# Moving all arithmetic off GpSimd in a fused attention and mixture-of-experts kernel

## What was changed

- GpSimd keeps only the setup and the scatters, with one tiny product ahead of each group of scatters.
- The modulation of the second norm moves to ScalarE, which applies scale and bias as it empties the transposed rows from PSUM. TensorE transposes them back, and ScalarE copies the result into the rows to be scattered.
- ScalarE squares the attention output straight from PSUM. VectorE multiplies it with the output gate, also from PSUM.
- The row gate ga is multiplied into Wo for each batch (256 columns) instead of into the projected rows. The residual sum is then one VectorE operation from PSUM.
- VectorE takes the two query products.
- W1 is loaded at once and split into high and low parts by VectorE in the setup, two experts at a time, in place of one expert a turn through a staging tile, ScalarE and GpSimd.
- gb is broadcast by TensorE into two PSUM banks at the end, and VectorE finishes all eight batches.
- The orders of the pieces on the engines are changed to fit.

```diff
+            sp.dma_start(W1[:, :, 1, :].bitcast(F32), w1T).then_inc(s["w1_in"], 16)
...
+            sp.wait_ge(s["gb_ps"], 1)
             yv = y_dram.rearrange("(b p n) d -> p b (n d)", p=P, b=B)
...
# GpSimd
-            def keys(b, u):
-                nc.gpsimd.tensor_tensor(QE[:], Q[:], ExpQ[:, 0, :], ALU.mult).then_inc(s["qe"], 1)
-            def queries_start(b, u):
-                nc.gpsimd.tensor_tensor(QS[:], Q[:], ExpB[:], ALU.mult).then_inc(s["qs"], 1)
-            def low_parts(b, u):
-                nc.gpsimd.tensor_tensor(W1[:, b, 1, :], Stage[:, 0, :], W1[:, b, 0, :].bitcast(F32), ALU.subtract).then_inc(s["w_lo"], 1)
...
-            pipeline(pool, (
-                "p1_keys+1 p1_starts+1 p2_project+0 p3_scatter-1 p2_weights+1 p3_rows+0 "
-                "p2_outgate+1"),
+            pipeline(pool, "p3_scatter-1", "0-1 p3_scatter:6 2-5 p3_scatter:7 6-15", early, p3_scatter=scatter)
...
# ScalarE
+                wait(act, "at_ps", b)
+                nc.scalar.activation(Sq[:, 2 * half:2 * half + 2, :], psO[:].rearrange("p (c v) -> p c v", c=2),
+                                     ACT.Square).then_inc(s["sq"], 1)
...
-                nc.scalar.copy(H2T, psT[:]).then_inc(s["h2T"], 1)
+                nc.scalar.activation(H2T[:], psT[:], ACT.Identity, scale=Cols[:, 3, bass.ds(b, 1)],
+                                     bias=Cols[:, 2, bass.ds(b, 1)]).then_inc(s["h2T"], 1)
+            def rows_back(b, u):
+                wait(act, "back_ps", b + 1)
+                wait(act, f"scat{u}", (b - u) * (16 * TOP * C // 2))
+                h2 = bank_back(b)[:].rearrange("p (o c d) -> p o c d", o=1, c=C).to_broadcast([P, TOP, C, D])
+                nc.scalar.copy(HR[u][:, :, :, 0:D], h2).then_inc(s["row_h"], 1)
+                nc.scalar.copy(HR[u][:, :, :, D:D + 1].rearrange("p k c o -> p k (c o)").bitcast(I32), Place[:, b, :, :]).then_inc(s["row_id"], 1)
...
# VectorE
+            def low_parts(n):
+                dve.wait_ge(s["w1_in"], 16)
+                e = slice(2 * n, 2 * n + 2)
+                v.tensor_copy(W1[:, e, 0, :], W1[:, e, 1, :].bitcast(F32)).then_inc(s["w_lo"], 1)
+                dve.wait_ge(s["w_lo"], 2 * n + 1)
+                v.tensor_tensor(W1[:, e, 1, :], W1[:, e, 1, :].bitcast(F32), W1[:, e, 0, :].bitcast(F32), ALU.subtract).then_inc(s["w_lo"], 1)
...
+            def output_gate(b, u, half):
+                wait(dve, "sq", 2 * b + half + 1)
+                wait(dve, "vg", C * b + C)
+                wait(dve, "oT_ps", 2 * b)
+                c = slice(2 * half, 2 * half + 2)
+                v.tensor_tensor(O[:, c, :], psO[:].rearrange("p (c v) -> p c v", c=2), Sg[u][:, c, :], ALU.mult).then_inc(s["o_sb"], 1)
...
+            def gated_wo(b, u):
+                wait(dve, "wo_fin", 1)
+                wait(dve, "rows_ps", b + 1)
+                wait(dve, "at_ps", b)
+                v.tensor_tensor(WoB[:], Wo[:], psT[:, 0:D].rearrange("p (o d) -> p o d", o=1).to_broadcast([P, 2, D]),
+                                ALU.mult).then_inc(s["wo_b"], 1)
             def project(b, u):
                 wait(dve, "at_ps", b + 1)
-                v.tensor_tensor(At, psO[:].rearrange("p (c d) -> p c d", c=C), Rows[u][:, 0:1, :].to_broadcast([P, C, D]),
-                                ALU.mult).then_inc(s["at_g"], 1)
+                v.tensor_tensor(X[:, b, :, :], psO[:].rearrange("p (c d) -> p c d", c=C), X[:, b, :, :], ALU.add).then_inc(s["x2"], 1)
...
+                v.tensor_tensor(QE[:], Q[:], ExpQ[:, 0, :], ALU.mult).then_inc(s["qe"], 1)
...
+                v.tensor_tensor(QS[:], Q[:], ExpB[:], ALU.mult).then_inc(s["qs"], 1)
...
# TensorE
+            def rows_back(b, u):
+                wait(pe, "s_tmp", 2 * b + 3 if bank_back(b) is psD else 0)
+                wait(pe, "lg", b + 1 if bank_back(b) is psT else 0)
+                for c in range(C):
+                    ins = nc.tensor.transpose(bank_back(b)[:, c * P:(c + 1) * P], H2T[:, c * P:(c + 1) * P], Id[:])
+                ins.then_inc(s["back_ps"], 1)
...
             run_blocks(pe, step)
+            pe.wait_ge(s["pick_all"], 1)
+            for b in range(B):
+                ins = mm(bank_gb(b), PickAll[:, b, :], RowsAll[:, 1, :], start=True, stop=True)
+            ins.then_inc(s["gb_ps"], 1)
```

More of the change, by code:

```diff
@@ L45 @@
 TURNS = (LATE - 2) // TURN
-POOL_OUT = (1, 5)
-DVE_OUT = tuple(b for b in range(B) if b not in POOL_OUT)
 START = 1
@@ L116, in build_program @@
         PickB = sa("PickB", [B, P])
-        RowsAll = Wmod[0:B, 0:4 * D].rearrange("b (j d) -> b j d", j=4)
-        Cols = sa("Cols", [P, 2, B])
-        Rows = [sa(f"Rows{u}", [P, 4, D]) for u in range(2)]
+        RowsAll = Wmod[0:B, 0:2 * D].rearrange("b (j d) -> b j d", j=2)
+        Cols = sa("Cols", [P, 4, B])
+        WoB = sa("WoB", [P, 2, D])
         St6 = sa("St6", [P, 2, C, 6])
@@ L126, in build_program @@
         HT = sa("HT", [P, T])
-        H2T = Xh[:].rearrange("p c d -> p (c d)")
+        H2T = sa("H2T", [P, T])
         Q, K = sa("Q", [P, T]), sa("K", [P, C, P])
@@ L193, in slot_free, with bank_gb, bank_back @@
                 wait(eng, f"ysc{r}", (turn - EB // TURN + 1) * (16 * BH))
+        def bank_gb(b):
+            return (pjA, pjB)[b // 4][:, b % 4 * D:(b % 4 + 1) * D]
+        def bank_back(b):
+            return psT if isinstance(b, int) and b >= EARLY else psD
         def bank_x(j, r):
@@ L202, in bank_y @@
             return psD if is_early(j) or r % 2 else psO
-        names = ("c_in wmod_in proj_in attn_in ident_a ident const silu_b cols_ps cols rows_ps rows rows_mul "
-                 "rows_fin rows_all rows_all_ps neg_b wo_fin bn1 mv1 lnv1 rstd1 xhat1 xT1 hT uT_ps uT q_ps q_sb gl_ps gl_sb k_ps k_sb vg_ps "
+        names = ("c_in wmod_in proj_in attn_in ident_a ident const silu_b cols_ps cols rows_ps rows_mul "
+                 "rows_fin pick_all gb_ps wo_b back_ps row_h rows_all rows_all_ps neg_b wo_fin bn1 mv1 lnv1 rstd1 xhat1 xT1 hT uT_ps uT q_ps q_sb gl_ps gl_sb k_ps k_sb vg_ps "
                  "relu ex1 ln1 g16 cum difk difq expk expq expb ktil qe hmask qblk qs ket_ps "
[L207 to L210, removed]
+                 "ket sc_ps pt ds_ps s_tmp s_st o_ps o_sb sq ms lnms rms onrm at_ps x2 bn2 mv2 lnv2 rstd2 "
+                 "xhat2 xT2 h2T lg_ps lg row_id rk4 sh ex sel sel2 carry count pos_ps slot w01 slotu scat0 scat1 "
+                 "w1_in w2_in w_lo cnt_ps tab_row tab_e pad_at padrow pads table decay xt_ps xt_hi xt_lo h_ps "
+                 "gelu w1_b y_ps ysum ygb yfin out_dma silu_act silu_dve rk01 rows_ab oT_ps held "
                  "cnt_e cnt_sb xin0 xin1 route place2 ys ids xblk0 xblk1 xblk2 xblk3 ysc0 ysc1 ysc2 ysc3 ysc4 ysc5 ysc6 ysc7 ysc8 xin2 vg oT ").split()
@@ L225, in last @@
             return isinstance(b, int) and b == B - 1
[L227 to L249, removed]
         def part(piece, which):
@@ L323, in nothing @@
             pass
[L325 to L333, removed]
         @block.sync
@@ L349, in _ @@
                 sp.dma_start(RmsW[j * HV:(j + 1) * HV, :], rms_w).then_inc(s["attn_in"], 16)
-            sp.dma_start(Stage[:, 0, :], w1T[:, 0, :]).then_inc(s["stage"], 16)
             sp.dma_start(W2[:], w2T.rearrange("p e (k d) -> p e k d", k=KH)).then_inc(s["w2_in"], 16)
-            with sp.Fori(0, E - 1) as e:
-                wait(sp, "w_lo", e + 1)
-                sp.dma_start(Stage[:, 0, :], w1T[:, bass.ds(e + 1, 1), :].rearrange("p o n -> p (o n)")).then_inc(s["stage"], 16)
             sp.wait_ge(s["padrow"], 2)
@@ L403, in _ @@
             for b in range(B):
[L404 to L407, removed]
+                sp.wait_ge(s["yfin"], b + 1)
                 sp.dma_start(ov[:, b, :, :], X[:, b, :, :]).then_inc(s["out_dma"], 16)
@@ L456, in carry_wait @@
                 nc.gpsimd.tensor_tensor(PadP[:], Id[:, 0:1], Id[:, 0:1], ALU.mult).then_inc(s["held"], 1)
-            def keys(b, u):
[L459 to L462, removed]
-                nc.gpsimd.tensor_tensor(QE[:], Q[:], ExpQ[:, 0, :], ALU.mult).then_inc(s["qe"], 1)
-            def queries_start(b, u):
-                wait(pool, "expb", b + 1)
-                wait(pool, "o_ps", C * b)
-                nc.gpsimd.tensor_tensor(QS[:], Q[:], ExpB[:], ALU.mult).then_inc(s["qs"], 1)
-            def low_parts(b, u):
-                wait(pool, "w_hi", b + 1)
-                nc.gpsimd.tensor_tensor(W1[:, b, 1, :], Stage[:, 0, :], W1[:, b, 0, :].bitcast(F32), ALU.subtract).then_inc(s["w_lo"], 1)
[L477 to L487, removed]
             def scatter(b, u):
-                wait(pool, "held", b + 6 if isinstance(b, int) and b >= EARLY else b)
+                wait(pool, "held", b + 6 if last(b) else b + 2 if isinstance(b, int) and b == EARLY else b)
                 wait(pool, "slotu", b + 1)
-                wait(pool, "h2", 2 * b + 2)
+                wait(pool, "row_h", b + 1)
                 wait(pool, "row_id", b + 1)
@@ L542, in _ @@
             act.wait_ge(s["cols_ps"], 1)
```

(131 more changed lines are left out.)

36 lines of the change are left out of this document (12 added, 24 removed), and 14 rows, old and new, of the table min_val.

## The program it belongs to

```python
mod = (silu(c) @ wmod).reshape(8, 6, 1, 128)
sa, ca, ga, sb, cb, gb = (mod[:, i] for i in range(6))
ga = sign(ga) * max(|ga|, 0.25)          # gb likewise
h = layernorm(x) * (1 + ca) + sa
# gated linear attention, 4 heads: q, k, v, decay g = log_sigmoid(h@gk_w1@gk_w2 + gk_b) / 16
o = gla_scan(q, k, v, g)
o = o * rsqrt(mean(o * o, per head) + eps) * rms_w * silu(h @ Wg)
x = x + ga * (o @ Wo)
h = layernorm(x) * (1 + cb) + sb
probs = softmax(h @ router_w.T)          # 8 experts, the best 2 of each token
y = sum over the 2 experts of prob * (gelu(h @ w1[e].T) @ w2[e].T)
out = x + gb * y
```

## The kernel as it stood

| | |
|---|---|
| median of 3 runs | 491.48 us (489.89 to 492.18) |
| profiled execution, its own time | 487.44 us |
| profiled execution, its span | 485.5 us |
| TensorE busy (matmul) | 376.9 us, 78% |
| VectorE busy | 323.0 us, 67% |
| ScalarE busy | 271.2 us, 56% |
| GpSimd busy | 265.1 us, 55% |
| GpSimd's indirect DMAs, lines 499 and 510 | 63.7 + 65.5 us |
| TensorE busy, 75 to 303 us | 183.2 us |
| TensorE busy, 350 to 455 us | 102.8 us |

### One profiled run, no edit

How to read it: one execution, slowest core, us unless ns; L and a number is a source line. 1 busy time by engine, 2 the same in 40 slices (tenths; PEclk the granted TensorE clock), 3 DMA queues, 4 the chain that set the end, 5 groups by cost and what they waited for, 6 DMA issues and landing times.

```text
span 485.5 us, 8511 instructions
## 1 busy us (share of the span) xinstructions
PE 376.9 (78%) x2308; PEld 308.4 (64%) x2309; DVE 323.0 (67%) x790; ACT 271.2 (56%) x584; POOL 265.1 (55%) x280
## 2 busy tenths in 40 slices
PE   3739589588689688698799687799999999999400
PEld 1226376376376375386486376699989999999400
DVE  3253767997997997897897996467574434343077
ACT  2675765935935936845844942457655565656200
POOL 4021134348348448348348447155778888888652
PEclk9969979779879889769759877799999999999855
DMA  7600000001001001001002001211344323221095
GB/s 214 231 0 24 0 0 23 0 16 52 1 13 55 0 12 55 0 5 60 0 6 72 0 12 55 58 50 47 99 121 121 97 76 85 67 82 38 7 359 160
DMA packets 27633, 28.79 MB, mean 59 GB/s; under 512 B 4525, under 2 KB 22336, under 8 KB 27472
## 3 DMA queue, kind: packets, MB, share of 16 engines
q1 hardware_dynamic: 23056, 19.92, 13.9%
q0 software_dynamic: 4544, 8.47, 5.3%
HBM read 16.62 MB, written 12.67 MB: 60 GB/s over the span
## 4 chain that ended last, share of the span: by engine, by line
PE 41%; DVE 18%; issue 12%; POOL 12%; ACT 11%; DMA 3%; SPq 2%; POOLq 0%; DVEq 0%; ACTq 0%
PE ps L1306 11%; POOL expert_rows L499 5%; PE ps L1162 5%; PE ps L1292 3%; PE ps L1294 3%; PE ps L1293 3%; POOL HR L248 3%; PE ps L1193 2%; ACT L607 2%; PE ps L1177 2%; DVE KT L839 2%; DVE Xh L923 2%; DVE Sm L961 1%; POOL W L475 1%; PE ps L1275 1%
## 5 line engine op out<-in xcount | busy, mean ns | idle before, releaser
L1306 PE MATMUL ps<-W,G 128*128 x624 | 76.0, 275 | 0.0
L499 POOL DMA_INDIRECT expert_rows<-HR,SlotI x64 | 63.7, 996 | 21.2 <-issue 21.2
L510 POOL DMA_INDIRECT expert_out<-YS,Ids x62 | 65.5, 1056 | 16.6 <-issue 13.6
L1306 PEld LDWEIGHTS ps<-W,G 128*128 128x128 f32 x624 | 73.1, 192 | 0.0
L690 ACT ACTIVATE G<-ps 128x512 f32<-128x512 f32 x78 | 46.3, 598 | 8.7 <-PE ps L1294 3.4
L1292 PE MATMUL ps<-XThi,W1b 128*128 128x256 f32 x156 | 47.8, 306 | 4.2 <-DVE XTlo L1075 2.2
L1069 DVE CAST W1b<-W 128x1024 fp32r x39 | 27.9, 716 | 32.8 <-PE ps L1294 29.1
L464 POOL TENSOR_TENSOR QE<-Q,ExpQ 128x512 f32<-128x512 f32 x8 | 12.0, 1496 | 61.1 <-ACT ExpQ L619 61.1
L1294 PE MATMUL ps<-XThi,W1b 128*128 128x256 f32 x156 | 44.5, 285 | 0.0
L1293 PE MATMUL ps<-XTlo,W1b 128*128 128x256 f32 x156 | 44.4, 285 | 0.0
L1177 PEld LDWEIGHTS ps<-QB,KT 128*128 128x128 f32 x256 | 36.2, 223 | 6.6 <-issue 3.4
(11 more groups left out here) (215 smaller groups left out, 891.5 us busy)
## 6 DMA issues: line engine op xcount, KB each, us to landing
XR<-expert_rows SPq DMA_DIRECT2D x39, 130.0 KB
Y<-expert_out SPq DMA_DIRECT2D x8, 512.0 KB, 6.8
Stage<-in_w1T SPq DMA_DIRECT2D x8, 256.0 KB, 2.8
W<-in_w2T SPq DMA_DIRECT2D x1, 2048.0 KB, 8.7
out<-X SPq DMA_DIRECT2D x8, 256.0 KB, 2.6
expert_rows<-PadRow SPq DMA_DIRECT2D x9, 130.0 KB
expert_rows<-HR,SlotI POOLq DMA_INDIRECT x64, 2.3
expert_out<-YS,Ids POOLq DMA_INDIRECT x62, 2.4
```

Source lines behind the costliest of these rows:

```text
L499: nc.gpsimd.indirect_dma_start(rows_dram, bass.IndirectOffsetOnAxis(ap=SlotI[u][:, k, c:c + 1], axis=0), HR[u][:, k, c, :], None, bounds_c ...
L510: nc.gpsimd.indirect_dma_start(y_dram, bass.IndirectOffsetOnAxis(ap=Ids[to][:, half, 0:1], axis=0), YS[to][:, half, :], None, bounds_check ...
L1306: ins = mm(bank_y(j, r)[:, half * D:(half + 1) * D], G[r % 2][:, k, t], w2, start=(k == 0), stop=(k == KH - 1))
```

## Measured

New time over old: 0.9736, so faster.

The changed kernel took 477.89 us (median of 4 runs, 475.34 to 479.7). The kernel before took 490.69 us beside it (489.14 to 492.18). The ratio is 0.9736 with a 95% interval of 0.9674 to 0.9798: 2.6% faster. The profiled execution took 475.34 us, its span is 473.6 us.

A forecast was written before the change was run, and what follows sets the result against it. VectorE was taken to bound the turn, together with a ring through GpSimd. The sum was 491.5 - 23 (seven turns) + 4 (W1 split) + 2 (end) = 474.5 us; predicted 474 us, range 461 to 488.

The forecast's parts named there:

- the contention: VectorE's add, four subtractions and two compares, slowed while GpSimd computes on SBUF, would get back 0.7 + 2.1 + 2.2 = 5.0 us a turn.
- the waits: In each turn, shorter waits were expected to give 1.5 us more, beyond the net -1.8 us of VectorE work.
- the setup: W1's split puts four casts (0.7) and four subtractions (1.4) on VectorE in the first turn: 8 us, half hidden, +4.
- the end: VectorE finishes eight batches alone: 24 operations of about 0.69, 16.6 us against 12.3 for six: +4, partly returned.
- The main cause: VectorE bounds the turn of about 36.9 us and is slowed while GpSimd computes on SBUF; all GpSimd arithmetic causing it goes.
- The new work: VectorE takes on two query products (1.4), output gate (1.4) and row gate (0.4): 3.2 us a turn.
- The turn: Each batch's turn would shorten by 3.3 us (1.8 net work, 1.5 shorter waits), 23 us over seven turns.
- The ring through GpSimd: Second bound of the turn beside VectorE: TensorE's transposes of modulated rows waited 1.50 us for GpSimd's second modulation; it goes.
- The block stage: TensorE's block stage was taken as unchanged, with no term in the sum.
- The strongest way to slower: ScalarE's squares, VectorE's PSUM gate, TensorE's next chunk form a serial ring: 2 us a turn beyond contention's return, 508 us.

## Afterwards

### Why the prediction was right, and where it was off

The forecast was 474 us, in a range of 461 to 488, from 491.5; measured were 477.9 us. Direction and cause were right, four terms of the sum were mis-sized (the contention, the waits, the setup and the end), two of them, the waits and the end, with the wrong sign, and one stretch that was taken as unchanged was not. That the sum came within 4 us of the result is in part luck, as the errors had both signs.

**The main cause: right.** The forecast said that VectorE bounds each turn (the time from one batch to the next, 36.7 us before and 33.7 after) and is slowed while GpSimd computes on SBUF. The main cause of the gain is that VectorE is no longer held back by GpSimd's arithmetic on SBUF. With spare products on GpSimd whose results nobody reads, put into the changed kernel, it took 500.4 us in place of 477.9 and VectorE's work went from 26.2 to 30.5 us a turn; with memsets of about the same length instead it took 478.1 us. The Trainium skill's page "SBUF — State Buffer", section "SBUF: two separate sides", states that the port pair that both share is an exclusive lock and not a bandwidth split, and that a VectorE operation with two SBUF inputs meets it only against a GpSimd operation that reads SBUF. The traces agree: beside the spare products a 256-column compare took 0.41 us, and its twin behind the start of a product 1.25, while a 512-column add kept 0.68 beside a memset.

**The size of the contention: too small.** The forecast counted 5.0 us a turn from an add, four subtractions and two compares. Over the four late turns these lost 0.4, 2.1 and 1.3 us, about 3.9 in all; in the one turn that the forecast read, the add and the second compare lost more than on average. It left out the scan, which it hadn't compared: 3.25 us beside GpSimd and 1.22 alone, 2.0 us a turn. The softmax product of 32 columns lost 1.0 us (1.18 against 0.19), the second norm's four operations and the product behind the compares 0.7 each. In all VectorE's work fell by 5.8 us a turn (31.9 to 26.2) net of about 3.1 us of new work, so about 8.9 us of stretching went. The new work was sized right: 0.69 and 0.67 for the query products, 0.69 for each half of the output gate, 0.41 for the row gate.

**The turn: less came out.** The forecast took 1.8 us of net work and 1.5 us of shorter waits, 3.3 us in each of seven turns, 23 us. Measured: 5.8 us of work, but 3.0 us of turn in the late turns and 17.2 us over all seven, since the first two turns, in which the scan had taken 1.22 us before as well, gained 1.7 and 1.6 us. The waits got longer, not shorter: VectorE's wait for TensorE's scores went from 2.9 to 19.3 us between 60 and 260 us, and that for ScalarE's head scale from 7.9 to 16.9. By these waits, once VectorE had room, the round through TensorE, ScalarE and VectorE set the turn; no run tests this.

**The ring through GpSimd: not shown.** The forecast named it as a second bound beside VectorE: TensorE waited 1.50 us for modulated rows that GpSimd hadn't finished. The run with spare products has no such hand-over and still has a turn of 37.5 us, about the 36.7 of before (its profiled execution was the slowest of four). How much the cut ring is worth by itself can't be read from it, as VectorE has new work there and other operations stretch. It stays open.

**The setup: too dear.** The split of W1 into high and low parts, new on VectorE, was put at 8 us with half of it hidden, +4. Its eight operations took 7.7 us (0.69 and 1.23 us in turn). The first scan came only 1.0 us later and the second was 0.8 us earlier (49.4 against 50.1): in the kernel before VectorE had waited 8.8 us for ScalarE ahead of its first sum of log gates, and three quarters of the split ran there.

**The end: the wrong sign.** The forecast had VectorE finish six batches at 476.6 us in the kernel before. That was a misreading: the chain of waits had been cut to its longest pieces, and the last piece in it wasn't the last operation. The timeline shows them running to 482.8, and the forecast's own 18 operations of 1.04 us come to 18.7 us, not 12.3. VectorE took 18.4 us for six batches beside GpSimd and 16.5 us for eight alone (16.6 had been forecast for the eight). So giving two batches to GpSimd had cost more than it saved. The operations in the kernel before:

```profile
465.74 1.25 POOL L329 TENSOR_TENSOR Y<-Y 128x512 f32<-128x512 f32 x1 [6.34 <-DMA Y<-expert_out]
465.86 1.69 DVE L333 TENSOR_TENSOR X<-Y,X 128x512 f32<-128x512 f32 x1
467.08 1.59 POOL L331 TENSOR_TENSOR Y<-Y,GBr 128x512 f32<-128x512 f32 x1
467.47 1.75 DVE L329 TENSOR_TENSOR Y<-Y 128x512 f32<-128x512 f32 x1
...
482.08 0.69 DVE L333 TENSOR_TENSOR X<-Y,X 128x512 f32<-128x512 f32 x1
```

The two engines take turns: an operation of 0.69 us becomes 1.7 while GpSimd has work. The step "+4, partly returned", +2 in the sum, measured -1.8 us from the first late block to the end.

**The block stage: not unchanged.** The forecast said that TensorE's block stage, the expert blocks that follow the turns, is unchanged. This step failed outright: +6.1 us from the eighth scan to the first late block. The new orders put the last batch's transposes after expert block 3; VectorE's norm wasn't ready, TensorE idled 2.5 us and then ran at a granted clock of 0.72 from 317 to 329 us. With these pieces one block later the clock held at 1.00 there, 3.7 us of the stretch came back, of which 1.6 were lost again behind it, and the kernel took 472.8 us (0.9693 of the kernel before, against 0.9736, with overlapping intervals). Of the 2.4 us left, 0.9 are a longer wait for the load of the first late block (1.9 us against 1.0 in the kernel before); the rest stays open. The Trainium skill's page "TensorE: Matmul & The Clock Gate", section "What's actually happening", calls the throttled clock the default that activity releases. The changed kernel's trace agrees, as the low level followed the idle time. That a wait costs the clock each time isn't shown: with memsets put on GpSimd the same wait of 2.52 us was followed by 1.00, and the low level had come 20 us earlier (0.50 from 296 to 302 us), with the stretch as long (111.3 us against 111.0). From the first late block on, the kernels are alike: TensorE's step is mostly 3.4 us.

**The strongest way to slower**, a serial ring of squares, gate and next chunk costing 2 us a turn more than the contention gives back, didn't come about. (Its sum, 491.5 + 14 + 4, is 509.5 and not 508.) Its waits exist: VectorE's gate waited 4.4 us in total for the squares between 60 and 260 us, which may be part of why the turn fell by less than the work.

### What to carry to other kernels

Work on GpSimd that reads SBUF isn't free beside VectorE, even if nobody waits for it: look for one VectorE instruction with two durations in one trace (here 1.22 and 3.25 us), add up the difference over all instructions of a turn, and only then ask what moving the work costs. The lost time isn't the lost turn: 4.3 us of stretching cost 3.8 us where it hit what TensorE waited for, and 5.8 us less work gave 3.0 us. When the bounding engine is relieved, read the next wait behind it before turning its saved work into saved time, and recheck every interleaving tuned to the old pace: here an order that was one block early made TensorE wait 2.5 us, in a stretch that got 6.1 us longer. An early end of a truncated list isn't the end of the engine's work; read it off the timeline.

### What the runs showed of the hardware

- GpSimd's memsets, 1.2 and 2.3 us long, left VectorE's two-input operations at 0.68 and 1.22 us, while products of 1.2 us held a 512-column product (1.52 in place of 0.69) and a 256-column compare (1.25 in place of 0.41) back for 0.8 us.
- An operation with one tensor input is held back by a product as well: the second norm's four subtract-and-multiply operations of 128 columns took 2.61 us together in the run with spare products and 1.10 in the changed kernel.
- After the same wait of 2.52 us TensorE's granted clock was 0.72 for 12 us in one trace and 1.00 in another; from the wait to the first late block they took 44.5 and 41.8 us.
- Even a small operation pays for the whole of GpSimd's: 32 columns took 1.18 us beside GpSimd's residual sum of 1.27 us, and 0.19 us without it.
